# Attention in quarters of the queries on two accumulator banks, token chains cut into pieces between its units, and expert outputs summed by channel

## The diff under test

Token groups become four of 8 tiles. Attention now runs by quarters of 1,024 queries, each on accumulator banks 0 and 1: quarters 0 and 1 against key tiles 0 to 15, then the same against tiles 16 to 31, then quarters 2 and 3 against all. The accumulators are closed, taken out and cleared six times in place of two; in segments 2 and 3 the taking adds to what the first pass left. The chains of groups 2 and 3 are cut into 17 pieces each, put ahead of units 4 to 20 and 22 to 38, on PSUM banks 2 and 3. Segments 0, 1 and the ends of the others are unrolled, the rest stays a loop. In the last layer the multiply reads its bank with the expert innermost and writes in that order, so that the reduction reads neighbours. Below, new code stands with the lines that stay around it, and of the removed code only what is changed in place.

```diff
-    GROUPS = [(0, GT), (GT, 2 * GT), (2 * GT, NT)]
+    GROUPS = [(i * GT, (i + 1) * GT) for i in range(NT // GT)]
...
+        SEGMENTS = [(0, 0, NP), (1, 0, NP), (0, NP, NT), (1, NP, NT), (2, 0, NT), (3, 0, NT)]
+        BASE = [sum(j1 - j0 for _, j0, j1 in SEGMENTS[:k]) for k in range(len(SEGMENTS))]
+        UNITS = [(quarter, j) for quarter, j0, j1 in SEGMENTS for j in range(j0, j1)]
+        COPIED = (0, 1, 4, 5)
+        def units(eng, k, alone, many):
+            quarter, j0, j1 = SEGMENTS[k]
+            first = U if k >= 3 else GT if k == 2 else j1 - j0
+            for i in range(first):
+                alone(BASE[k] + i)
+            if first < j1 - j0:
+                with eng.Fori(first // U, (j1 - j0) // U - 1) as it:
+                    many(it)
+                for i in range(j1 - j0 - U, j1 - j0):
+                    alone(BASE[k] + i)
+        CHAINS = {n: (g, n - n0) for g, n0 in ((2, 4), (3, 22)) for n in range(n0, n0 + 17)}
...
+        def chain_pe(pe, n):
+            g, piece = CHAINS.get(n, (0, None))
+            if piece is None:
+                return
+            if piece in (0, 2):
+                i = 2 * g + piece // 2
...
+                last.then_inc(sem("geo_projected"), 1)
+            if piece in (13, 15):
+                pe.wait_ge(sem("f_split"), g + 1)
+                pe.wait_ge(sem("f_doubled"), 2 * g + 2)
+                pe.wait_ge(sem("geo_taken"), 2 * g + 2)
+                if piece == 15:
+                    pe.wait_ge(sem(f"fT_out{3 * g % 2}"), (3 * g) // 2 + 1)
+                for m in range(2) if piece == 13 else (2,):
+                    bank = ps[:, 2 + m % 2, :].bitcast(F16)
+                    for k in range(GT):
+                        last = pe.transpose(bank[:, k * P:(k + 1) * P], F4[:, GT * g + k, SPLITS[m][1]:SPLITS[m][1] + P],
+                                            ident16[:, :])
+                    last.then_inc(sem("fT_done"), 1)
...
+        def chain_act(act, n):
+            g, piece = CHAINS.get(n, (0, None))
...
+                act.wait_ge(sem("geo_transposed"), i + 1)
+                act.wait_ge(sem("geo_projected"), i - 1)
+                act.activation(geoT[:, i % 2, :], ps[0:GEO, 2, :], ACT.Copy).then_inc(sem("geoT_ready"), 1)
+            elif piece == 6:
+                act.wait_ge(sem("glogit_ready"), g + 1)
+                act.activation(gate[:, ts], glogit[:, ts], ACT.Exp, scale=-1.0).then_inc(sem("gate_exp"), 1)
+            elif piece == 8:
+                act.wait_ge(sem("ln_centred"), g + 1)
+                act.activation(sq[:, ts, :], xc[:, ts, :], ACT.Square).then_inc(sem("ln_squared"), 1)
+            elif piece == 10:
+                act.wait_ge(sem("ln_var"), g + 1)
+                act.activation(s[:, 5:8:2, ts], s[:, 4:8:2, ts], ACT.Sqrt).then_inc(sem("ln_root"), 1)
+            elif piece == 12:
...
+        def chain_dve(dve, ch, n):
+            g, piece = CHAINS.get(n, (0, None))
+            if piece == 3:
+                taken_dve(dve, 2 * g, 3)
+            elif piece == 5:
+                taken_dve(dve, 2 * g + 1, 3)
+                gate_logits(dve, ch, g)
+            elif piece == 7:
+                gate_dve(dve, ch, g)
+            elif piece == 9:
+                spread_dve(dve, ch, g)
+            elif piece == 11:
+                feats_dve(dve, ch, g)
+            elif piece in (14, 16):
+                for m in range(2) if piece == 14 else (2,):
+                    if (3 * g + m) % 2:
+                        chain_out(dve, g, m)
...
         def attention_act(act):
...
+            def exponentials(n, u, quarter, j):
+                s_in = ps[:, 4 + u % 2 * 2:6 + u % 2 * 2, :]
+                act.wait_ge(sem("scores_done"), n + 1)
+                if u % 2 == 0:
+                    act.activation(eh[:, u, :].rearrange("p (b n) -> p b n", b=2), s_in, ACT.Exp, scale=1.0 / FSCALE ** 2)
+                act.activation(e32[:, u, :].rearrange("p (b n) -> p b n", b=2), s_in, ACT.Exp, scale=1.0 / FSCALE ** 2,
+                               accum_out=racc[:, bass.ds(j, 1), quarter]).then_inc(sem("exp_done"), 1)
+            def take(k):
+                if k in COPIED:
+                    quarter = SEGMENTS[k][0]
+                    act.wait_ge(sem("att_done"), k + 1)
+                    act.activation(attT[:, quarter * SLOT:quarter * SLOT + BANK], ps[:, 0, :], ACT.Copy)\
+                        .then_inc(sem("att_out_act"), 1)
+            for k, (quarter, j0, j1) in enumerate(SEGMENTS):
+                def alone(n):
+                    if n == BASE[k] + 2 and k:
+                        take(k - 1)
+                    chain_act(act, n)
+                    exponentials(n, n % U, *UNITS[n])
+                def many(it):
                     for u in range(U):
...
+                        exponentials(it * U + BASE[k] + u, u, quarter, it * U + j0 + u)
+                units(act, k, alone, many)
...
         def attention_dve(dve, ch):
...
+            def split(n, u, pairs):
+                dve.wait_ge(sem("exp_done"), n + 1)
+                if u % 2 == 1:
+                    dve.tensor_copy(eh[:, u, :], e32[:, u, :]).then_inc(sem("eh_done"), 1)
+                    dve.wait_ge(sem("eh_done"), pairs + 1)
+                dve.tensor_tensor(el[:, u, :], e32[:, u, :], eh[:, u, :], ALU.subtract).then_inc(sem("e_split"), 1)
+            def take(k):
+                quarter = SEGMENTS[k][0]
+                dve.wait_ge(sem("att_done"), k + 1)
+                for c in range(2):
+                    dst = attT[:, quarter * SLOT + c * BANK:quarter * SLOT + (c + 1) * BANK]
+                    if k not in COPIED:
+                        if c == 0:
+                            dve.wait_ge(sem("att_out_act"), quarter + 1)
+                            dve.wait_ge(sem("att_out_dve"), k)
+                        last = dve.tensor_tensor(dst, dst, ps[:, c, :], ALU.add)
+                    elif c:
+                        last = dve.tensor_copy(dst, ps[:, c, :])
+                last.then_inc(sem("att_out_dve"), 1)
+            for k, (quarter, j0, j1) in enumerate(SEGMENTS):
+                def alone(n):
+                    if n == BASE[k] + 1 and k:
+                        take(k - 1)
+                    chain_dve(dve, ch, n)
+                    split(n, n % U, n // 2)
+                def many(it):
                     for u in range(U):
...
+                        split(it * U + BASE[k] + u, u, it * (U // 2) + BASE[k] // 2 + u // 2)
+                units(dve, k, alone, many)
...
         def attention_pe(pe):
...
+            def scores(slot, quarter, j):
                 for c in range(2):
+                    col = quarter * SLOT + c * BANK
...
+            def clear(k):
+                if k:
+                    pe.wait_ge(sem("att_out_act"), len([x for x in COPIED if x < k]))
+                    pe.wait_ge(sem("att_out_dve"), k)
+                else:
                     pe.wait_ge(sem("WT_ready"), 4)
+                for c in range(2):
+                    pe.matmul(ps[:, c, :], zero16[:, :], M_hh[:, c * BANK:(c + 1) * BANK], start=True, stop=False,
+                              skip_group_check=True)
+            def known(tiles):
+                pe.wait_ge(sem("fT_out0"), (tiles // GT * 3 + 1) // 2)
+                pe.wait_ge(sem("fT_out1"), tiles // GT * 3 // 2)
+            known(NP)
+            for n in range(2):
+                scores(n, *UNITS[n])
+            pe.wait_ge(sem("exp_done"), 1)
+            scores(0, *UNITS[2])
+            for k, (quarter, j0, j1) in enumerate(SEGMENTS):
+                def alone(n):
+                    chain_pe(pe, n)
+                    if n + 3 < len(UNITS):
+                        if n + 3 in (BASE[2], BASE[2] + GT):
+                            known(NP + GT if n + 3 == BASE[2] else NT)
+                        pe.wait_ge(sem("exp_done"), n + 2)
+                        scores((n + 3) % 2, *UNITS[n + 3])
+                    if n == BASE[k]:
+                        clear(k)
+                    pe.wait_ge(sem("e_split"), n + 1)
+                    weigh(n % U, UNITS[n][1])
+                def many(it):
                     for u in range(U):
...
+                        scores((u + 1) % 2, quarter, it * U + j0 + u + 3)
+                        pe.wait_ge(sem("e_split"), it * U + BASE[k] + u + 1)
+                        weigh(u, it * U + j0 + u)
+                units(pe, k, alone, many)
+                for c in range(2):
                     last = pe.matmul(ps[:, c, :], zero16[:, :], M_hh[:, c * BANK:(c + 1) * BANK], start=False,
                                      stop=True, skip_group_check=True)
                 last.then_inc(sem("att_done"), 1)
+            pe.wait_ge(sem("exp_done"), len(UNITS))
+            pe.wait_ge(sem("att_out_act"), 3)
+            pe.wait_ge(sem("att_out_dve"), 5)
             for t in range(NT):
...
                 dve.wait_ge(sem("y_done"), t + 1)
```

(139 more changed lines are left out.)

## The computation

```python
def tok(item_ids, ...):                       # 32 x 128 ids
    geo_delta = concat(fourier[ids], visit[ids]) @ w_proj.T * valid
    gate = 0.2 * sigmoid(concat(emb[ids], geo_delta) @ w_gate + b_gate) * valid
    return emb[ids] + gate * geo_delta

def attn(feats):                              # feats: layernorm of the above
    f = l2norm(feats.reshape(4096, 64))
    att = softmax(f @ f.T, axis=-1) @ f       # every token against every token
    return l2norm(0.8 * f + 0.2 * att)
...
def experts(x):                               # last layer, 8 experts
    H = gelu(x @ W1 + b1)
    probs = softmax(H @ Wg + bg)
    best = argmax(probs)
    return sum(where(best == e, probs[:, e] * (H @ Wd[e] + bd[e]), 0) for e in range(8))
```

## Baseline

| What | Before |
|---|---|
| median time (range), us | 975.21 (971.26 to 976.46) |
| profiled execution, us | 971.56 |
| span of its trace, us | 969.8 |
| TensorE matmuls busy, us | 697.6 |
| VectorE busy, us | 750.4 |
| ScalarE busy, us | 544.5 |
| GpSimd busy, us | 261.6 |
| attention's subtractions (line 526), count and mean | 128, 1,225 ns |
| exponentials in float32 (line 497), count and mean | 128, 1,022 ns |

### Profiler output for the unedited kernel

How to read it: one execution, slowest core, us unless ns; L and a number is a source line. 1 busy time by engine, 2 the same in 40 slices (tenths; PEclk the granted TensorE clock), 3 DMA queues, 4 the chain that set the end, 5 groups by cost and what they waited for, 6 DMA issues and landing times.

```text
span 969.8 us, 12535 instructions
## 1 busy us (share of the span) xinstructions
PE 697.6 (72%) x3718; PEld 414.4 (43%) x3749; DVE 750.4 (77%) x1063; ACT 544.5 (56%) x1218; POOL 261.6 (27%) x282
## 2 busy tenths in 40 slices
PE   0233942899899997389999999999555140577996
PEld 0232432344344444256676666666335120423442
DVE  0225926788688888769999999999677989774898
ACT  0133813988688884278778878778432184255000
POOL 7777850000000001033535545543300103100000
PEclk9985965999999999699999999999767575697899
DMA  2232110000000000100000000000000000000000
GB/s 22 23 21 24 16 12 1 0 0 0 1 0 0 0 0 1 43 1 1 2 0 0 0 0 0 0 1 1 1 0 1 0 0 0 0 1 1 1 22 22
DMA packets 18316, 5.25 MB, mean 5 GB/s; under 512 B 16336, under 2 KB 17264, under 8 KB 18288
## 3 DMA queue, kind: packets, MB, share of 16 engines
q0 software_dynamic: 3072, 2.50, 3.0%
q1 hardware_dynamic: 15216, 2.41, 1.4%
HBM read 3.84 MB, written 1.05 MB: 5 GB/s over the span
## 4 chain that ended last, share of the span: by engine, by line
PE 54%; DVE 21%; POOL 11%; issue 8%; ACT 5%; DVEq 0%; DMA 0%; ACTq 0%; POOLq 0%
POOL R L1640 10%; PE ps L570 9%; PE ps L562 5%; PE ps L563 5%; PE ps L1516 4%; PE ps L826 4%; PE ps L805 4%; PE ps L781 3%; PE ps L846 3%; PE ps L638 2%; ACT R L939 2%; DVE xc L265 1%; PE ps L807 1%; DVE R L1460 1%; PE ps L646 1%
## 5 line engine op out<-in xcount | busy, mean ns | idle before, releaser
L526 DVE TENSOR_TENSOR R<-R 128x1024 f16<-128x1024 f32 x128 | 156.8, 1225 | 36.3 <-ACT R L497 33.8
L939 ACT ACTIVATE R<-ps,R 128x128 f32<-128x128 f32 x512 | 146.4, 381 | 13.8 <-PE ps L826 8.6
L570 PE MATMUL ps<-R,F 128*128 128x512 f16 x512 | 130.8, 379 | 2.5 <-DVE R L526 2.5
L497 ACT ACTIVATE R<-ps 128x1024 f32<-128x1024 f32 x128 | 129.4, 1022 | 0.0
L562 PE MATMUL ps<-R 128*128 128x512 f16 x256 | 97.8, 382 | 5.5 <-ACT R L497 4.4
L563 PE MATMUL ps<-R 128*128 128x512 f16 x256 | 97.6, 381 | 0.0
L1017 DVE COPY R<-ps 128x512 f32<-128x512 f32 x128 | 87.6, 685 | 7.0 <-PE ps L826 6.1
L805 PE MATMUL ps<-KZ,qs 128*128 128x512 f32 x256 | 91.7, 440 | 1.3 <-ACT R L939 1.1
L1007 DVE TENSOR_REDUCE R<-ps 128x4 f32<-128x512 f32 x128 | 87.2, 682 | 5.9 <-PE ps L807 3.7
L826 PE MATMUL ps<-ident,R 128*128 128x128 f32 x512 | 77.6, 274 | 9.2 <-DVE R L1017 7.2
L495 ACT ACTIVATE R<-ps 128x1024 f16<-128x1024 f32 x64 | 65.5, 1023 | 29.4 <-PE ps L563 29.0
(11 more groups left out here) (330 smaller groups left out, 1486.8 us busy)
## 6 DMA issues: line engine op xcount, KB each, us to landing
R<-L_tok_fourier_table_dram,idx POOLq DMA_INDIRECT x32, 3.2
R<-in_L_ffn_wq_dram SPq DMA_DIRECT2D x32, 1.0 KB
R<-n_L_tok_visit_table_dram,idx POOLq DMA_INDIRECT x32, 3.0
R<-in_L_tok_emb_table_dram,idx POOLq DMA_INDIRECT x32, 3.2
F<-in_L_ffn_Wd_dram SPq DMA_DIRECT2D x2, 256.0 KB
out_dram<-h SPq DMA_DIRECT2D x1, 512.0 KB, 3.3
R<-in_L_ffn_fc_w_dram SPq DMA_DIRECT2D x16, 1.0 KB
cols<-in_L_ffn_fc_b_dram SPq DMA_DIRECT2D x16, 0.1 KB
```

The lines of the kernel that those rows point to most:

```text
L497: act.activation(e32[:, u, :].rearrange("p (b n) -> p b n", b=2), s_in, ACT.Exp, scale=1.0 / FSCALE ** 2, accum_out=racc[:, bass.ds(it * ( ...
L526: dve.tensor_tensor(el[:, u, :], e32[:, u, :], eh[:, u, :], ALU.subtract)\
L570: pe.matmul(ps[:, 2 * slot + c, :], F4[:, bass.ds(j, 1), C:3 * C].rearrange("p t c -> p (t c)"), part[:, u, c * BANK:(c + 1) * BANK], star ...
L939: last = act.activation(Pb[:, e, g * P:(g + 1) * P], ps[:, e, g * P:(g + 1) * P], ACT.Exp, bias=negmax[:, e, g:g + 1])
```

## Expected

The prediction took TensorE to bound attention away from boundaries, and VectorE to pace the units with chain pieces and the experts. From 975.2 us it took 23 for attention and 3 for the experts: 949 us, range 938 to 963.

## On the chip

Change in run time: +0.41%.

The changed kernel takes 976.94 us (975.75 to 981.81) against 974.67 us of before in the same runs: ratio 1.0041, with a 95% interval of 1.0024 to 1.0058. The forecast was 949 us, so neither the direction nor the size came out. The profiled span went from 969.8 to 973.7 us.

The account below looks back on a forecast made before the run.

Parts of the forecast that it names:

- The hole of 48 us: Attention, 124 to 172 us: hardly any unit runs while the last sixteen tiles' chain finishes; the change takes it off the path.
- VectorE sets the pace where the pieces stand, so 17 us stay on the path: Attention units with chain pieces between: VectorE bounds; chain costs about 24 us, 34 units give back 7, 17 stay.
- that engine's slack: Attention units where the chain runs between: VectorE has about 0.2 us spare a unit, 7 us over 34 units.
- the 24 us of the estimate: VectorE's cost of the chain split into two groups: the old 19.68 us, with its short instructions paid twice.
- Pieces that make TensorE wait are the strongest way to slower, at 990 us: Attention: TensorE waits on each piece, its lower clock doubles some 25 units, about 990 us; chance of slower 0.05.
- the 0.53 that was feared: TensorE's granted clock in the old chain, the lower level it might fall to in attention if it waits on pieces.
- The sum of 23 us for attention: Attention's net gain: the 48 us hole, less 17 us left on the path, less 6 to 8 us for boundaries.
- More boundaries cost 6 to 8 us: Attention: four more boundaries, each with a closing, an add and a clearing, half hidden under the chain, cost 6 to 8 us.
- The experts give about 5 us if reading PSUM at a stride is free, nothing if not; counted as 3: Experts: reduction falls to 0.69 us; about 5 us gained unless the strided multiply takes 1.03 in exchange; 3 counted.
- The prediction's two rates alone, 1.79 and 1.72 us a tile: Experts: VectorE paces at 1.79 us a tile with gaps before; TensorE would bound at 1.72 if the strided multiply is free.

## Looking back

### Why the prediction was wrong in attention and right in the experts

The main cause of the measured outcome is the place of the chains' pieces on ScalarE. ScalarE runs up to three attention units ahead of the unit that TensorE weighs (multiplies with the features), and each piece was put only one unit behind the piece that it waits for on another engine. From 92 to 242 us ScalarE then stopped for 48.7 us in all ahead of such pieces, and TensorE in its turn waited 40.2 us for exponentials. With the segments in another order, and each of ScalarE's pieces three units behind its source, ScalarE's waits for pieces were 1.0 us, TensorE's for exponentials 5.2 us, and the kernel took 939.03 us; with the same instructions in that same order, but the pieces close together, it took 977.0 us. With ScalarE's pieces alone put back to one unit behind their sources, and all other pieces left apart, it took 965.81 us: about 27 of the 38 us are ScalarE's pieces, and how the rest divides is open.

- **The hole of 48 us goes off the path.** It did: TensorE had work from 92 us on. But the time came back as a new wait inside the units, 48.7 us of ScalarE's, so that attention ended 9.1 us later than before (383.94 against 374.81 us).
- **VectorE sets the pace where the pieces stand, so 17 us stay on the path.** This step failed. The prediction took each piece as so much work of one engine and set it against that engine's slack. The work itself was estimated well: VectorE's instructions for the pieces, from 92 to 242 us, add up to 24.6 us, against the 24 us of the estimate. But from 140 to 223 us VectorE was busy only 50.14 of 83 us, and TensorE 56.23. What bound was the latency of a chain that passes from engine to engine: ScalarE came to its first piece too early and stopped there for 2.72 us, though the scores of its next unit lay ready, and it waited for another engine at 14 more crossings.
- **Pieces that make TensorE wait are the strongest way to slower, at 990 us.** The mechanism was named, with the lower clock as its price, and slower was given a chance of 0.05. The diff shows both halves of it: it puts piece after piece on neighbouring units, and the three units of lead are in the order of scores and weighing. The granted clock was 0.88 from 140 to 223 us, not the 0.53 that was feared. Most of the loss is waiting: from 92 to 242 us TensorE stood idle for 41.1 us, against 11.5 us with the pieces apart.
- **The sum of 23 us for attention.** It holds for well placed pieces, if anything too low: with the pieces apart (and a seventh segment) the attention's result was turned from 345.90 us on, 374.81 - 345.90 = 28.9 us earlier than in the kernel before. There TensorE and VectorE were both nearly full, busy 138.53 and 134.31 of 150 us. The estimate of the work was sound, the claim that work alone counts was not.
- **More boundaries cost 6 to 8 us.** Not shown as such. A seventh segment left the time as it was (977.0 against 976.94 us), but with the waits for pieces still there.
- **The experts give about 5 us if reading PSUM at a stride is free, nothing if not; counted as 3.** The first branch came true, and the 3 was a hedge between the two: multiply 690 ns as before, reduction 686 instead of 1,029 ns, and the stage 5.4 us shorter. TensorE then sets the pace: 23 tiles' outputs come without a break in 39.50 us, 39.50 / 23 = 1.72 us each. The prediction's two rates alone, 1.79 and 1.72 us a tile, would give only 32 x 0.07 = 2.2 us. What went is mostly the work left on VectorE after TensorE's last output, 9.0 us before and 3.9 us after.

### What to carry to other kernels

When a chain that crosses engines is cut into pieces between the steps of a software pipeline, place each piece by when its engine gets there, not by its number. Here ScalarE, with a lead of three steps, waited at its crossings when its piece stood one step behind the one it waits for, and hardly at all when it stood three steps behind; two was not tried. Price such a chain twice, by the work on the busiest engine and by the crossings: placed too close, ScalarE's instructions at 15 crossings cost it 48.7 us of waiting, 3.2 us each on the mean. A stretch in which no engine is near full, as the one here with 68% for the busiest, can be a sign of the second; look then at which short instructions the waits stand in front of.

### What the runs showed of the hardware

VectorE's multiply took 690 ns for 128x512 float32 whether it read PSUM in order or 64 elements apart, while the reduction took 1,029 ns reading SBUF 64 elements apart and 686 ns in order. The Trainium skill (SBUF — State Buffer, Door 1: The DMA port swizzle) states that a stride beyond a 16-byte line of SBUF costs, and that PSUM has lines of 8 bytes where non-contiguous access slows matmuls. The reduction agrees for SBUF, 1.5 times the time; for VectorE's reading of PSUM no such cost shows in these traces.
